# Another partition layout of states and channels in a selective scan, with one load per channel row

**Trace summary.** One profiled execution on the slowest core, in us unless ns is written; L12 is line 12 of the kernel. 1 busy time (PEld: TensorE's weight loads), 2 busy tenths in 40 slices (PEclk: granted clock), 3 DMA queues, 4 the chain that ended last, 5 costly groups with the idle time before them and its releaser, 6 DMA issues. The chain is left out here.

```text
span 628.1 us, 8244 instructions
## 1 busy us (share of the span) xinstructions
PE 487.6 (78%) x2102; PEld 334.1 (53%) x2102; DVE 404.4 (64%) x567; ACT 240.4 (38%) x402; POOL 293.0 (47%) x258
## 2 busy tenths in 40 slices
PE   5882232676989869778697999999999999999910
PEld 1310000144536545355454778788888888888710
DVE  0688584999999999998998588533333333333204
ACT  3546432851439314443144343522222222222103
POOL 0264754983797738973387150032222233333324
PEclk9565566676997969889699999999999999999975
DMA  2599989999799978997915944423333333332245
GB/s 86 145 293 319 308 263 285 283 299 265 210 288 247 281 213 220 285 255 233 292 50 173 401 148 117 142 43 52 52 51 51 52 54 57 51 52 35 26 97 196
DMA packets 44092, 109.46 MB, mean 174 GB/s; under 512 B 13184, under 2 KB 29568, under 8 KB 34944
## 3 DMA queue, kind: packets, MB, share of 16 engines
q1 hardware_dynamic: 36896, 99.59, 54.3%
q0 software_dynamic: 7152, 9.34, 9.1%
HBM read 91.18 MB, written 19.05 MB: 175 GB/s over the span
## 5 line engine op out<-in xcount | busy, mean ns | idle before, releaser
L1229 POOL TENSOR_TENSOR hc<-h,cc 128x512 f32<-128x512 f32 x128 | 161.2, 1277 | 118.7 <-DVE h L894 87.4
L894 DVE TENSOR_TENSOR_SCAN h<-bank,wide_dx 128x512 f32<-128x512 f32 x128 | 151.2, 1212 | 8.5 <-ACT bank L771 5.4
L1250 POOL DMA_INDIRECT acc_rows<-ob,lst x39 | 60.9, 1561 | 168.8 <-ACT ob L839 159.0
L622 PE MATMUL bank<-w,xbT 128*128 x468 | 117.4, 400 | 1.5 <-DVE ab L1116 0.9
L771 ACT ACTIVATE bank<-wide_delta,aneg 128x512 f32<-128x512 f32 x120 | 80.2, 688 | 63.1 <-DVE h L894 50.7
L622 PEld LDWEIGHTS bank<-w,xbT 128*128 128x128 f32 x468 | 85.1, 188 | 18.6 <-issue 2.0
L877 DVE TENSOR_TENSOR wide_dx<-wide_dx,bank 128x2048 f32<-128x2048 f32 x31 | 70.6, 2278 | 22.0 <-DMA wide_dx<-delta_rows 21.8
L642 PE MATMUL bank<-w,aT 128*128 x312 | 73.8, 379 | 1.7 <-DVE aT L1122 1.7
L1116 DVE TENSOR_TENSOR ab<-bank,sg 128x512 f32<-128x512 f32 x39 | 27.0, 692 | 74.5 <-PE bank L622 71.3
L541 PE MATMUL bank<-xhi,wg_hi 128*128 128x512 f32 x128 | 48.8, 466 | 24.2 <-DVE act L976 16.1
L642 PEld LDWEIGHTS bank<-w,aT 128*128 128x128 f32 x312 | 58.8, 189 | 11.4 <-issue 2.2
(11 more groups left out here) (142 smaller groups left out, 537.2 us busy)
## 6 DMA issues: line engine op xcount, KB each, us to landing
wide_dx<-delta_rows SPq DMA_DIRECT2D x124, 256.0 KB, 5.5
wide_delta<-delta_rows SPq DMA_DIRECT2D x120, 256.0 KB, 5.9
w<-in_w SPq DMA_DIRECT2D x6, 1024.0 KB, 8.1
xb<-slots SPq DMA_DIRECT2D x39, 128.0 KB, 2.1
w_raw<-in_w SPq DMA_DIRECT2D x8, 512.0 KB, 5.6
xT<-in_xT SPq DMA_DIRECT2D x4, 512.0 KB, 6.2
delta_rows<-lnt SPq DMA_DIRECT2D x32, 64.0 KB, 5.7
delta_rows<-rel SPq DMA_DIRECT2D x32, 64.0 KB, 6.6
```

The costliest lines, as they stand in the source:

```text
L622: mm = nc.tensor.matmul(dst[i % 2][:, :], xbT[:, i % 2, x, k, :], w1_flat[:, ds(base + ((w * DT + k) * 2 + half) * INTER, INTER)], start=( ...
L894: nc.vector.tensor_tensor_scan(out=h[:, n % 4, :], data0=da[(NG * b + n) % 3][:, :], data1=wide[1][(NG * b + n) // 4 % RING][:, n % 4, :], ...
L1229: po.tensor_tensor(out=hc[:, n % 8, :], in0=h[:, n % 4, :], in1=cc[:, b % 2, :], op=ALU.mult).then_inc(hc_ready, 1)
L1250: po.indirect_dma_start(out=acc_d, in_=ob[:, i % 2, :], in_offset=None, compute_op=ALU.add, out_offset=bass.IndirectOffsetOnAxis(ap=lst[:, ...
```

**Timings so far.**

| What | Value |
|---|---|
| Median of three runs (lowest to highest) | 630.25 us (629.1 to 634.07) |
| The profiled execution's own time, and its span | 629.93 us, 628.1 us |
| Scan instructions: first and last start | 23.7 us, 336.1 us |
| VectorE busy, 60 to 100 us | 24.21 of 40 us, DMA share 0.95 |
| VectorE busy, 200 to 250 us | 47.12 of 50 us, DMA share 0.85 |
| VectorE busy, 400 to 628 us | 76.73 of 228 us, TensorE 197.55 |
| One scan of a group, 128x512 | 1.212 us, 128 of them |
| `drive` of a quad, 128x2048 | 2.278 us, 31 of them |

**Reference program.**

```python
xp = einsum('bld,pd->blp', x, W_x)                    # delta_p (64), B (16), C (16)
delta = softplus(einsum('blr,dr->bld', delta_p, W_dt) + b_dt)
A_bar = exp(einsum('bld,dn->bldn', delta, -exp(A_log)))
Bx = einsum('bld,bln->bldn', delta, B_proj) * x[..., None]
for t in range(L):
    h = A_bar[:, t] * h + Bx[:, t]                    # h: channels x 16 states
    y[:, t] = einsum('bdn,bn->bd', h, C_proj[:, t])
```

**Change tried.** State s and channel c were on partition 8s + c. Now channels 0 to 5 of state s are on partitions 6s + c (0 to 95), and channels 6 and 7 on 96 + 2s + (c - 6). The tables that select or spread by partition (`a_log`, `ysel`, `bcsel`, `sel`) follow the new order. A tile's load was four transfers, each of two channel rows to 32 partitions 4 apart (256 KB); it is now eight, each of one row to 16 partitions, 6 apart for channels 0 to 5 and 2 apart for 6 and 7 (128 KB). The semaphore counts follow: 128 per tile where they were 64.

```diff
+FAR, FAR_ROWS = 6, 6 * NS
...
         def wide_is_in(eng, what, k):
             turn, p = place(what, k)
-            eng.wait_ge(wide_in[what][p], 64 * (turn + (0 if what == 1 and p == 0 else 1)))
+            eng.wait_ge(wide_in[what][p], 16 * GC * (turn + (0 if what == 1 and p == 0 else 1)))
...
                 rows = dd_d[b, what, c // 4, c % 4].rearrange("c q l -> c (q l)")
-                for j in range(4):
-                    sp.dma_start(wide[what][p][j::4, :, :].rearrange("p q l -> p (q l)"),
-                                 rows[j::4, :].unsqueeze(0).to_broadcast([NS, 2, 4 * L])
-                                 ).then_inc(wide_in[what][p], 16)
+                for j in range(GC):
+                    at_ = wide[what][p][FAR_ROWS + j - FAR::GC - FAR] if j >= FAR else wide[what][p][j:FAR_ROWS:FAR]
+                    sp.dma_start(at_.rearrange("p q l -> p (q l)"),
+                                 rows[j:j + 1, :].to_broadcast([NS, 4 * L])).then_inc(wide_in[what][p], 16)
...
-    a_log = np.asarray(inputs["L0_attn_A_log"]).reshape(DT, 4, 4, GC, NS).transpose(4, 3, 0, 2, 1).reshape(P, NG)
+    row = np.arange(P)
+    state = np.where(row < FAR_ROWS, row // FAR, (row - FAR_ROWS) // (GC - FAR))
+    chan = np.where(row < FAR_ROWS, row % FAR, FAR + (row - FAR_ROWS) % (GC - FAR))
+    a_log = np.asarray(inputs["L0_attn_A_log"]).reshape(DT, 4, 4, GC, NS).transpose(4, 3, 0, 2, 1)
+    a_log = a_log[state, chan].reshape(P, NG)
...
-    state, chan = row // GC, row % GC
...
-            sel[row % 32 == GC * k + c, k, c::GC] = 1
+            sel[np.ix_(row % 32 == GC * k + c, [k], chan == c)] = 1
```

More of the change, by code:

```diff
@@ L1450 @@
     }
-    row = np.arange(P)
-    state, chan = row // GC, row % GC
     ysel = np.zeros((P, 4, 32), np.float32)
```

**Effect.** Change in run time: +8.9%.

The changed kernel takes 686.16 us (685.59 to 688.61) where the kernel before, timed beside it, takes 629.67: a ratio of 1.089, 95% interval 1.083 to 1.095. It is 56 us slower, where 9 us faster had been forecast.

The account below looks back on a forecast made before the run. VectorE was taken to pace the scans except between 30 and 110 us, bound by tile transfers. Faster transfers would save 11 us there, about 9 with SyncE's issues nearly the bound, giving 621 us, range 608 to 634.

Parts of the forecast that it names:

- VectorE set the pace after 110 us: Scans from 110 us on: VectorE waits hardly at all for tile loads, so only the early stretch can be shortened.
- the wait for them between 30 and 110 us: Early scans: VectorE waits 21.3 us for loaded tiles and 3.5 us for decays; some 25 us at most can be saved.
- The first failed step: Early tile loads: the new spread lifts the mean from 293 to about 345 GB/s, 61 us instead of 72, saving 11 us.
- the 13 of 16: Tile loads of the change: 16 rows 6 apart would reach 13 of 16 ports, by the skill's port swizzle.
- The second failed step: SyncE's tile issues: a one-row load takes 0.42 us, so 16 per quad make 6.7 us, under VectorE's 7.1.
- The rival that the prediction named: SyncE in all scans: issues stay at 0.59 us, 128 take 76 us per sequence, time about 655 us; no separate chance given.
- The 75 us: Scans after 110 us: the length the prediction gave a sequence, against 76 us of tile issues and 7.4 of stores.
- slower by over 1%: Whole kernel: the outcome given chance 0.15, beside 0.57 for faster by over 1% and 0.28 for within 1%.

**Why the prediction was wrong.**

It was wrong in direction: 621 us was forecast, and the time went from 629.67 to 686.16.

**The main cause: the number of loads that SyncE has to issue.** A tile came in four loads and now comes in eight, and an issue takes 0.589 us whether it brings 256 KB (0.592 before), 128 KB or half of that. A sequence's 128 tile loads take SyncE 16 x 5.05 = 81 us with the gaps between them, and its 16 stores of delta and delta times x about 8 more; with the odd longer issue a sequence takes 90.8 us, where VectorE had needed 77.9. From 150 to 380 us SyncE waits 1.0 us in all. With the eight loads in the old layout the kernel took 686.64 us; with half the bytes per load, on the new layout, 682.87; and four loads of 256 bytes more per tile, beside transfers left as they were, 668.44. So of the 56 us lost half the bytes account for about 3, and the layout, with eight loads, for none; the issues make the loss.

**Right of the kernel before: VectorE set the pace after 110 us.** From 110 to 345 us it waited 0.5 us for these tiles. That the wait for them between 30 and 110 us could be won back was not shown, since no run made that stretch shorter. The loss came on both sides of that line: the tenth quad's product started 23 us later (134.4 against 111.3), and then each sequence was 13 us longer.

**The first failed step: that the new spread would speed the transfers**, from a mean of 293 to about 345 GB/s, inferred from weights and x, which go to all 128 partitions and reach 362 to 437 GB/s. With the layout alone, in four loads per tile, the rate where only tiles move fell from 284 to 249 GB/s, the mean from 28 to 100 us fell from 293 to 263, and the kernel took 639.17 us, 1.5% more than before. The change's own loads, of one row to 16 partitions 6 apart, moved 244 GB/s from 30 to 100 us, but with the DMA engines busy 0.84 of that stretch, where they had been busy 0.98; how fast they would be without the limit of the issues isn't shown. That weights move faster shows that the DMA engines can do more; it doesn't show that the partitions of the destination are what holds the tile loads back. The Trainium skill, "SBUF — State Buffer", "Door 1: The DMA port swizzle", gives the port of each partition. Counted by that table, an estimate, 16 rows 6 apart reach 13 or 14 of the 16 ports and the two loads to partitions 96 to 127 reach 8, while the old loads, 32 rows 4 apart, had reached all 16. So it gave the new spread no advantage over the old one, and the 13 of 16 was no ground for faster transfers; no run here shows ports.

**The second failed step, and the one that decides: that the issue of a one-row load would take 0.42 us**, since its pattern is simpler, so that 16 issues per quad, 6.7 us, would fit under VectorE's 7.1. It took 0.589, and a quad's 16 take 10.1 us with their gaps. The 0.42 came from the stores to DRAM and the 0.34 from weight loads after the scans, issues of other kinds. The nearest rows said otherwise: the tile loads themselves never went under 0.512 us, and a load of x with quite another pattern took 0.597. A value for a new load should have been taken from the loads of its own line and stretch.

**The rival that the prediction named was the right mechanism, sized too small.** It was that an issue stays at 0.59 us and SyncE then binds all scans, at 655 us: 128 issues of 0.592 and 7.4 us of stores against 75 us, 8 us more in each of three or so sequences. The 75 us was 77.9 in the trace of before, which by itself would have made the loss smaller. Two things were missing. A group of eight follows the last after 5.05 us, so a load costs 0.63 us with its gaps, and a sequence 90.8 us instead of 83. And the first sequence was taken as it was, where SyncE's queue sets it too (from 30 to 150 us it waited 4.1 us, where it had waited 28.0): the first ten quads lost 23 us, with the eight loads in the old layout as well. Both together give the whole: 23 us early and 13 in each sequence for the 22 quads that follow (2.75 sequences, 35 us), against 57 us at the last scan. At 15%, slower by over 1% was rated far too low for a kernel whose issuer, at 0.59 us each, had no room for twice as many.

The Trainium skill, "Perfetto Trace Analysis", "What "DMA-bound" means", lists a second kind of DMA-bound kernel beside one bound by the DMA engines: the issuing engine's sequencer track is solid with DMA slices. The trace after agrees: groups of 4.96 us every 5.05 us, while the DMA engines move 210 GB/s on average, less than the 284 they had reached before.

What stays open is why the new layout moves its tiles more slowly. It was seen with two rows per load, in pairs such as channels 0 and 3 or 6 and 7; which of the partitions or engines get in each other's way was not tried.

**What to carry to other kernels.**

Before one load is split into several, multiply the issues per round by the time that the issuing engine's own rows show for loads of that kind, gaps included, and set it against the round's length: here 128 x 0.63 us and the stores against 78 us decided everything. An engine that does nothing but issue can bind a kernel, and the sign is in the trace: its waits vanish (1.0 us in 230 here), its issues stand back to back, and the DMA engines begin to idle. A faster transfer inferred from other transfers to other places is a guess until the layout is tried alone.

**What the runs showed of the hardware.**

- The issue of a tile load on SyncE takes about as long whatever its size (medians): 0.579 us for 256 bytes, 0.589 for 64 and 128 KB, 0.518 and 0.592 for 256 KB in two kernels.
- A tile's transfers to partitions 3 apart and to 32 adjacent ones ran at 249 GB/s, those to partitions 4 apart at 284, with the DMA engines full in both.
- From 150 to 310 us a load of 256 KB landed in 4.7 us (median) with the DMA engines 0.89 busy, one of 128 KB in 2.8 us with them 0.73 busy, and the issue took the same 0.59 us in both: its length showed nothing of how busy they were.
